# Attention block on one core: order of the first loads, place of the weight splits and of a bias product

## The chip, the cores and the metric

The kernel runs on one core of a Trainium2 chip. The metric is device time in microseconds (us) of one execution. The engines of the core work in parallel, each with its own instruction queue: TensorE (PE, matmul; PEld is its weight load), VectorE (DVE), ScalarE (ACT), GpSimd (POOL) and SyncE (SP), which here issues every DMA. An engine takes its instructions strictly in order; a wait on a semaphore stops everything behind it on that engine. TensorE's granted clock has two levels, 1.2 and 2.4 GHz, shown as 0.50 and 1.00.

## The reference

For each of 16 images of 32 x 32 tokens with 512 channels:

```python
x = ft.reshape(B, N, C)                       # 16, 1024, 512
qkv = x @ w_qkv + b_qkv
q, k, v = split(qkv.reshape(B, N, 8, 3 * 64)) # 8 heads of 64
attn = softmax(einsum('bxhd,byhd->bxyh', q, k) * 64 ** -0.5, axis=2)
res = einsum('bxyh,byhd->bxhd', attn, v).reshape(B, N, 512)
return res @ w_out + b_out + x
```

All data is float32.

## The kernel before

Every float32 operand is split into a high and a low part, `hi` (a rounded copy made by ACT) and `lo` (value minus `hi`), and every product of the projections is three matmuls, hi*hi, hi*lo and lo*hi. With 4 channel tiles of 128, a projection tile takes 12 matmuls (`TERMS`).

The work is laid out by hand on a line of numbered slots (`SLOTS`). A batch (image) has 64 steps, one a slot; a step is 2 key tiles of 128 against 512 queries of one head. Four steps make a unit, two units a head. All engines walk the same slots, and for each slot each engine issues its part of the work that is listed there. Batch 0 starts at slot -8 (`BEGIN_SLOT`); its first step is slot 0. What belongs to a slot:

- "ring" tiles: row-max matmuls (L574, reduced on DVE in L809) and the transposition of the maxima (L582, `shift_rows` L819), in two PSUM banks;
- "fill" tiles, in the two PSUM banks 3 and 7: the qk projection of a head and token half (`("qk", h, half)`), the v projection of a token tile (`("v", group, t)`), the transposes of the outputs (L564) and the output projection. `banks_in_turn` gives a fill the bank that is free first, and `claim` makes PE wait until the tile that used the bank before has been read (`BEFORE_IN_BANK`);
- `step_scores` of the next step (L606, L608), ACT's two exponentials per key tile (L708, L709), the low part `p_lo` of the probabilities on POOL (L471) or DVE (L828), and `step_pv` of the step before (L628 to L632), which sums into PSUM bank 6 (`PV_BANK`).

In slots -8 and -7 stand qk(0,0) and qk(0,1), head 0 and token halves 0 and 1; in -6 v tile 0, in -5 the first row-max tile (it reads `q_hi_hi`, whose upper partitions a DMA copies, L409, when ACT has written the lower ones, L691), v tiles 1 and 2 and a second row-max tile; in -4 v tiles 3 and 4, in -3 and -2 qk(1,0) and v tile 5, in -1 v tile 6, the scores of step 0 and the bias product; from slot 0 on the steps run.

Ahead of the slots lies the loading. SP issues, in this order, weight part 0 (4 tiles of 128 x 512, 256 KB each), the 4 tiles of x's first token half, weight part 1, x's second half, the biases (`qk_bias`, two `v_bias`, `out_bias`), weight part 2 and part 3 (w_out), the first 3 x tiles of batch 1; then it walks the slots and issues the copies of q_hi and k. Parts 0 to 3 share 8 places in `o_heads`, so that parts 2 and 3 wait until the low part of part 0 and of part 1 is made. ACT makes the high parts and DVE the low parts: part 0 and x, then part 1 (these ahead of the slots), part 2 in slot -5, part 3 and the value bias in slot -4. A whole part is waited for at once (one semaphore a part), and x by token half. DVE first fills `k_shift` and `q_shift` (three memsets, L741, L742, L747), and PE and DVE's first splits stand behind these. In slot -1 PE multiplies the value bias through w_out (L500 to L502, 12 matmuls into bank 6) and waits (L505) until DVE has added the result to `out_bias` (L771). `out_bias` is first used by POOL in slot 54.

Of the kernel before, what the change touches and what calls it, by code (L numbers as in the profile page):

```python
# [6 lines left out]
P = 128  # L7
BATCH, HEIGHT, WIDTH, CH = 16, 32, 32, 512
TOKENS = HEIGHT * WIDTH
HEADS, DIM = 8, 64  # L10
# [41 lines left out]


# [70 lines left out]
def rank(w):  # L124
# [6 lines left out]
    if kind == "v":  # L131
# [5 lines left out]
             "o_transpose": TOKEN_TILES, "project": TOKEN_TILES}  # L137
# [16 lines left out]
EMPTIED_AFTER = {"qk": 1.7, "v": 1.0, "project": 1.1, "o_transpose": 0.8}  # L154
# [58 lines left out]
def attention_block(nc: bass.Bass, x, xT, w_qkv, b_qkv, w_out, b_out, out):  # L213
# [6 lines left out]
    with ExitStack() as ctx:  # L220
# [34 lines left out]
        stage = o_heads  # L255
# [12 lines left out]
        weights_in = [sem(f"weights_in{k}") for k in range(W_PARTS)]  # L268
        consts_in = sem("consts_in")
        w_hi_done = sem("w_hi_done")  # L270
        w_lo_done = sem("w_lo_done")
        bias_product = sem("bias_product")
        bias_split = sem("bias_split")
        bias_ready = sem("bias_ready")
        consts_ready = sem("consts_ready")
        fixed_ready = sem("fixed_ready")
        first_x_loaded = [sem(f"first_x_loaded{k}") for k in range(HALVES)]
# [11 lines left out]
        first_x_lo_done = sem("first_x_lo_done")  # L289
# [11 lines left out]
        zeroed = sem("zeroed")  # L301

# [22 lines left out]
        def stage_slot(part, c):  # L325
            return (part * CH_TILES + c) % TOKEN_TILES
# [29 lines left out]
        def x_arrived(engine, b, n):  # L356
            if b == 0:
                engine.wait_ge(first_x_loaded[n // CH_TILES], 16 * CH_TILES)
# [5 lines left out]
        def _(sp):  # L364
# [3 lines left out]
            def weight_loads(part):  # L368
                for c in range(CH_TILES):
                    slot = stage_slot(part, c)  # L370
                    if part >= 2:

                        sp.wait_ge(w_lo_done, (part - 2) * CH_TILES + c + 1)
                    src = w_view[:, c, part * HALF:(part + 1) * HALF] if part < 3 else wo_view[:, c, :]
                    sp.dma_start(stage[:, slot, :], src).then_inc(weights_in[part], 16)

            def x_load(b, n):
                half, c = divmod(n, CH_TILES)
                src = xT[b, c * P:(c + 1) * P, half * HALF:(half + 1) * HALF]
                if b == 0:  # L380
                    sp.dma_start(x_stage(b, n), src).then_inc(first_x_loaded[half], 16)
                else:

                    sp.wait_ge(first_x_lo_done, X_PARTS)
# [3 lines left out]
            weight_loads(0)  # L388
            for n in range(CH_TILES):
                x_load(0, n)  # L390
            weight_loads(1)
            for n in range(CH_TILES, X_PARTS):
                x_load(0, n)
            with nc.allow_non_contiguous_dma(reason="biases, once"):
                sp.dma_start(qk_bias[:, :], b_qkv.rearrange("(h e) -> e h", e=QKV)[0:P, :]).then_inc(consts_in, 16)
# [60 lines left out]
        def _(pool):  # L456
# [3 lines left out]
                                    base=0, pattern=[[-1, P]], channel_multiplier=1).then_inc(consts_ready, 1)  # L460

# [12 lines left out]
            def y_bias(b, t):  # L474
                if b == 0 and t == 0:
                    pool.wait_ge(bias_ready, 1)
# [15 lines left out]
        def _(pe):  # L492
            pe.wait_ge(consts_ready, 2)
            pe.wait_ge(fixed_ready, 1)

            def bias_through_w_out():

                pe.wait_ge(bias_split, CH_TILES)
                for c in range(CH_TILES):
                    nc.tensor.matmul(psum[:, PV_BANK, :], bias_hi[:, c, :], wout_hi[:, c, :], start=c == 0, stop=False)  # L500
                    nc.tensor.matmul(psum[:, PV_BANK, :], bias_hi[:, c, :], wout_lo[:, c, :], start=False, stop=False)
                    last = nc.tensor.matmul(psum[:, PV_BANK, :], bias_lo[:, c, :], wout_hi[:, c, :], start=False,  # L502
                                            stop=c == CH_TILES - 1)
                last.then_inc(bias_product, 1)
                pe.wait_ge(bias_ready, 1)  # L505
# [10 lines left out]
            def terms_of(w):  # L516
# [5 lines left out]
                if w[0] == "v":  # L522
# [3 lines left out]
                    def v_cols(weights):  # L526
# [3 lines left out]
                                       v_cols(wqkv_hi), v_cols(wqkv_lo))  # L530
                slot = w[1] % O_SLOTS
# [8 lines left out]
            def fill(b, w, first, last):  # L540
                if first == 0:
                    claim(b, w)
                    if b == 0:
                        wait(pe, w_lo_done, CH_TILES * weights_for(w))
                    if w[0] == "project":
                        wait_work(pe, done, b, ("o_transpose", w[1]))
                    else:
                        half = w[2] if w[0] == "qk" else w[2] // Q_TILES
                        if b == 0:
                            wait(pe, first_x_lo_done, CH_TILES * (half + 1))  # L550
                        else:
# [84 lines left out]
            for g, batches in SLOTS:  # L636
# [14 lines left out]
                if g == -1:  # L651
                    bias_through_w_out()
# [254 lines left out]
```

## Time and profile before

| | |
|---|---|
| three timed runs | 3899.39, 3899.88 and 9526.74 us, median 3899.88 |
| the profiled execution | 3898.04 us, span 3896.3 us |
| PE, ACT, DVE, POOL busy | 98%, 78%, 69%, 51% of the span |
| granted TensorE clock, mean | 0.999 |

The third timed run stands apart from the other two; the profiled execution agrees with those. Times in the rows are in us from the start of the span. A busy PE includes the tails of pipelined matmuls: a matmul is shown with some 0.39 us although one starts every 0.23 us.

### The profile page before, as it was taken

The numbers are of one execution on the slowest core, as the hardware profiler recorded it, in microseconds if no ns is written. First come the engines' busy times: TensorE is split into PE (matmuls) and PEld (weight loads), VectorE is DVE, ScalarE is ACT, GpSimd is POOL, SyncE is SP. The second block draws the span as 40 slices with busy tenths as digits, with TensorE's granted clock in tenths as the row PEclk, the third lists the DMA queues.
The fourth block names the chain that finished last, engine by engine and source line by source line (L and its number), as shares of the span: only waits on it lengthen the run. The fifth ranks groups of instructions, "written<-read, shape, count | busy, mean of one in ns | idle before, by whom it ended". The sixth has DMA issues, their size and how long they took to land.

```text
span 3896.3 us, 97290 instructions
## 1 busy us (share of the span) xinstructions
PE 3821.6 (98%) x39180; PEld 3138.6 (81%) x39180; DVE 2674.6 (69%) x4387; ACT 3023.8 (78%) x5141; POOL 1982.4 (51%) x1022
## 2 busy tenths in 40 slices
PE   7999999999999999999999999999999999999998
PEld 5888788887888878888888888878888788787886
DVE  6776667666676676667766676676766766766665
ACT  6887878778787787877878788787887877878776
POOL 2454544545445464454644546455454544545444
PEclk9999999999999999999999999999999999999999
DMA  3021111211112121121211211112111110111111
GB/s 93 20 54 43 55 47 26 58 37 55 47 26 64 34 55 47 26 66 29 56 47 29 69 26 53 47 35 65 26 53 47 45 56 25 51 49 43 50 26 52
DMA packets 100723, 178.50 MB, mean 46 GB/s; under 512 B 16192, under 2 KB 16192, under 8 KB 100288
## 3 DMA queue, kind: packets, MB, share of 16 engines
q1 hardware_dynamic: 100288, 172.29, 16.0%
q8 instruction: 323, 5.29, 0.6%
q14 instruction: 112, 0.92, 0.1%
HBM read 71.57 MB, written 33.55 MB: 27 GB/s over the span
## 4 chain that ended last, share of the span: by engine, by line
PE 89%; ACT 3%; issue 2%; POOL 2%; DVE 2%; DMA 1%; SPq 0%; ACTq 0%; DVEq 0%; POOLq 0%
PE psum L555 36%; PE psum L574 13%; PE psum L606 11%; PE psum L608 11%; PE psum L628 6%; PE psum L632 6%; PE psum L630 5%; PE psum L564 1%; POOL xT_lo L465 1%; ACT p_hi L709 1%; POOL p_lo L471 1%; DVE max_parts L809 1%; PE psum L582 1%; ACT p_full L708 1%; ACT q_hi_hi L691 0%
## 5 line engine op out<-in xcount | busy, mean ns | idle before, releaser
L471 POOL TENSOR_TENSOR p_lo<-p_full,p_hi 128x1024 f16<-128x1024 f32 x768 | 1646.7, 2144 | 1739.2 <-ACT p_hi L709 1739.2
L708 ACT ACTIVATE p_full<-psum,prob_bias 128x512 f32<-128x512 f32 x2048 | 1429.5, 698 | 633.7 <-PE psum L608 624.0
L809 DVE TENSOR_REDUCE max_parts<-psum 128x1 f32<-128x512 f32 x2048 | 1377.1, 687 | 708.7 <-PE psum L574 702.6
L709 ACT ACTIVATE p_hi<-psum,prob_bias 128x512 f16<-128x512 f32 x2048 | 1425.9, 696 | 0.0
L628 PEld LDWEIGHTS psum<-v_parts,p_hi 128*128 128x128 f16 x8192 | 744.2, 98 | 239.5 <-issue 149.7
L574 PE MATMUL psum<-k_lo_hi,q_hi_hi 128*128 128x512 f32 x2048 | 850.3, 436 | 14.2 <-DMA q_hi_hi<-q_hi_hi 6.4
L628 PE MATMUL psum<-v_parts,p_hi 128*128 128x65 f16 x8192 | 858.2, 193 | 4.3 <-POOL p_lo L471 2.7
L630 PE MATMUL psum<-v_parts,p_hi 128*128 128x64 f16 x8192 | 852.1, 192 | 0.0
L632 PE MATMUL psum<-v_parts,p_lo 128*128 128x65 f16 x8192 | 849.7, 194 | 0.0
L606 PE MATMUL psum<-q_hi_hi,k_lo_hi 128*128 128x512 f32 x2048 | 807.4, 394 | 19.4 <-DVE q_shift L819 16.3
L608 PE MATMUL psum<-q_shift,k_shift 128*128 128x512 f32 x2048 | 802.3, 392 | 0.0
L630 PEld LDWEIGHTS psum<-v_parts,p_hi 128*128 128x128 f16 x8192 | 753.6, 97 | 2.5
L632 PEld LDWEIGHTS psum<-v_parts,p_lo 128*128 128x128 f16 x8192 | 754.1, 97 | 0.0
L606 PEld LDWEIGHTS psum<-q_hi_hi,k_lo_hi 128*128 128x128 f32 x2048 | 385.6, 188 | 110.7 <-DVE q_shift L819 22.2
L608 PEld LDWEIGHTS psum<-q_shift,k_shift 128*128 128x128 f32 x2048 | 385.6, 188 | 68.2
L574 PEld LDWEIGHTS psum<-k_lo_hi,q_hi_hi 128*128 128x128 f32 x2048 | 387.6, 189 | 65.3 <-issue 13.7
L555 PE MATMUL psum<-xT_hi,wqkv_hi 128*128 128x512 f32 x1024 | 409.3, 400 | 13.8 <-DVE xT_lo L765 13.5
L555 PE MATMUL psum<-xT_lo,wqkv_hi 128*128 128x512 f32 x1024 | 403.5, 394 | 0.0
L828 DVE TENSOR_TENSOR p_lo<-p_full,p_hi 128x1024 f16<-128x1024 f32 x256 | 337.7, 1319 | 95.4 <-ACT p_hi L709 91.5
L555 PE MATMUL psum<-xT_hi,wqkv_lo 128*128 128x512 f32 x1024 | 401.3, 392 | 0.0
L819 DVE SCALAR_TENSOR_TENSOR q_shift<-psum,identity 4x512 fp32r<-4x512 f32 x256 | 173.7, 679 | 277.0 <-PE psum L582 273.5
L555 PE MATMUL psum<-wqkv_hi,xT_hi 128*128 128x256 f32 x1024 | 290.5, 284 | 9.6 <-POOL xT_lo L465 7.3
(66 smaller groups left out, 4714.9 us busy)
## 6 DMA issues: line engine op xcount, KB each, us to landing
q_hi_hi<-q_hi_hi SPq DMA_DIRECT2D x256, 128.0 KB, 2.2
k_shift<-k_lo_hi SPq DMA_DIRECT2D x256, 128.0 KB, 2.2
y_tile<-in_x SPq DMA_DIRECT2D x125, 256.0 KB, 2.7
result<-y_tile SPq DMA_DIRECT2D x125, 256.0 KB, 2.0
x_in<-in_xT SPq DMA_DIRECT2D x121, 256.0 KB, 2.9
o_heads<-in_L_conv_w_qkv SPq DMA_DIRECT2D x12, 256.0 KB, 4.4
p_full<-in_xT SPq DMA_DIRECT2D x4, 256.0 KB, 5.1
o_heads<-in_L_conv_w_out SPq DMA_DIRECT2D x4, 256.0 KB, 3.2
```

The lines of the kernel that those rows point to most:

```text
L471: nc.gpsimd.tensor_tensor(p_lo[:, g % LO_SLOTS, :, :], p_full[:, g % 2, :, :], p_hi[:, g % HI_SLOTS, :, :], ALU.subtract).then_inc(p_lo_re ...
L555: matmul = nc.tensor.matmul(bank(b, w)[:, 0:width], stationary, moving, start=n == 0, stop=n == TERMS - 1)
L574: nc.tensor.matmul(bank(b, w), q_hi_hi[:, h % 2, q0:q0 + P], k_lo_hi[:, h % 2, k_half * HALF:(k_half + 1) * HALF], start=True, stop=True). ...
L606: nc.tensor.matmul(scores(g, n), k_lo_hi[:, h % 2, keys], q_hi_hi[:, h % 2, cols], start=True, stop=False)
L608: nc.tensor.matmul(scores(g, n), k_shift[:, h % 2, keys], q_shift[:, h % 2, cols], start=False, stop=True).then_inc(scores_ready, 1)
L628: nc.tensor.matmul(pv[:, qt, :], hi, v_parts[:, kt, h, DIM:DIM + PV_W], start=kt == 0 and qt == 0, stop=False, skip_group_check=True)
L630: nc.tensor.matmul(pv[:, qt, 0:DIM], hi, v_parts[:, kt, h, 0:DIM], start=False, stop=False, skip_group_check=True)
L632: last = nc.tensor.matmul(pv[:, qt, :], lo, v_parts[:, kt, h, DIM:DIM + PV_W], start=False, stop=kt == TOKEN_TILES - 1, skip_group_check=True)
L708: nc.scalar.activation(p_full[:, g % 2, n, :], scores(g, n), ACT.Exp, scale=SCALE, bias=prob_bias[:, :])
L709: nc.scalar.activation(p_hi[:, g % HI_SLOTS, n, :], scores(g, n), ACT.Exp, scale=SCALE, bias=prob_bias[:, :]).then_inc(exp_done, 1)
L809: nc.vector.reduce_max(max_parts[:, u % 2, q_tile, k_half:k_half + 1], bank(b, w), AX.X).then_inc(done["row_max"], 1)
L828: nc.vector.tensor_tensor(p_lo[:, g % LO_SLOTS, :, :], p_full[:, g % 2, :, :], p_hi[:, g % HI_SLOTS, :, :], ALU.subtract).then_inc(p_lo_re ...
```

## The change

- SP's loads alternate: tile c of weight part 0, tile c of x's first half; then `qk_bias`, x's second half, part 1, part 2, the other biases. w_out is loaded in the slots, after the copies of qk(0,1), into `y_tile` and a place of `x_in`, and waits for the low part of x's second half. The first x tiles of batch 1 are loaded at slot 0 and wait for the low part of w_out.
- Every load has its semaphore; ACT, DVE and, for qk(0,0), PE take weight and x tiles one by one.
- Part 1 is split inside the slots, after qk(0,0) has been read. Parts 2 and 3 are copied by ACT two tiles a slot in slots -5 to -2, the value bias in slot -1; POOL makes their low parts.
- POOL does the three memsets of the shift rows.
- The bias product is a fill tile in slot 10 of batch 0, in one of the two fill banks; DVE adds it to `out_bias` there. PE's wait for it is gone.

```diff
+BIAS_SLOT = 10
 def fills_of_slot(b, c):
+    if b == 0 and c == BIAS_SLOT:
+        parts.append((("bias", 0), 0, TERMS))
-EMPTIED_AFTER = {"qk": 1.7, "v": 1.0, "project": 1.1, "o_transpose": 0.8}
+EMPTIED_AFTER = {"qk": 1.7, "v": 1.0, "project": 1.1, "o_transpose": 0.8, "bias": 1.1}
...
-        def stage_slot(part, c):
-            return (part * CH_TILES + c) % TOKEN_TILES
+        def stage(part, c):
+            if part < 3:
+                return o_heads[:, (part * CH_TILES + c) % TOKEN_TILES, :]
+            return y_tile[:, c, :] if c < Y_SLOTS else x_in[:, 1, :]
...
         @block.sync
-            def weight_loads(part):
-                for c in range(CH_TILES):
-                    if part >= 2:
-                        sp.wait_ge(w_lo_done, (part - 2) * CH_TILES + c + 1)
+            def weight_load(part, c):
+                if part == 2:
+                    sp.wait_ge(w_lo_done[0], c + 1)
+                if part == 3:
+                    sp.wait_ge(first_x_lo_done[1], CH_TILES)
             def x_load(b, n):
-                    sp.wait_ge(first_x_lo_done, X_PARTS)
+                    sp.wait_ge(w_lo_done[3], CH_TILES)
-            weight_loads(0)
-            for n in range(CH_TILES):
-                x_load(0, n)
-            weight_loads(1)
+            for c in range(CH_TILES):
+                weight_load(0, c)
+                x_load(0, c)
+            with nc.allow_non_contiguous_dma(reason="biases, once"):
+                sp.dma_start(qk_bias[:, :], b_qkv.rearrange("(h e) -> e h", e=QKV)[0:P, :]).then_inc(qk_bias_in, 16)
             for n in range(CH_TILES, X_PARTS):
                 x_load(0, n)
+            for c in range(CH_TILES):
+                weight_load(1, c)
+            for c in range(CH_TILES):
+                weight_load(2, c)
...
-            weight_loads(2)
-            weight_loads(3)
-            for n in range(X_SLOTS):
-                x_load(1, n)
             for g, batches in SLOTS:
+                if g == 0:
+                    for n in range(X_SLOTS):
+                        x_load(1, n)
                     for w in completed_in_slot(b, c):
                         if w[0] == "qk":
                             copy_hi(b, w[1], w[2])
+                        if b == 0 and w == ("qk", 0, 1):
+                            for k in range(CH_TILES):
+                                weight_load(3, k)
         @block.gpsimd
+            nc.gpsimd.memset(k_shift[0:DIM, :, :].bitcast(f32), 0.0).then_inc(zeroed, 1)
+            nc.gpsimd.memset(q_shift[0:DIM, :, :].bitcast(f32), 0.0)
+            pool.wait_ge(zeroed, 1)
+            nc.gpsimd.memset(k_shift[0:Q_TILES, :, :].bitcast(f32), 1.0).then_inc(shift_rows_ready, 1)
+            for part in range(2, W_PARTS):
+                for c in range(CH_TILES):
+                    pool.wait_ge(w_hi_done, part * CH_TILES + c + 1)
+                    hi, lo = weight_part(part, c)
+                    nc.gpsimd.tensor_tensor(lo, stage(part, c), hi.bitcast(f32), ALU.subtract).then_inc(w_lo_done[part], 1)
+            pool.wait_ge(consts_in, 48)
+            for c in range(CH_TILES):
+                pool.wait_ge(w_hi_done, W_PARTS * CH_TILES + c + 1)
+                nc.gpsimd.tensor_tensor(bias_lo[:, c, :], v_bias[:, c:c + 1].broadcast_to([P, P]), bias_hi[:, c, :].bitcast(f32),
+                                        ALU.subtract).then_inc(bias_split, 1)
         @block.tensor
-            def bias_through_w_out():
...
-                last.then_inc(bias_product, 1)
-                pe.wait_ge(bias_ready, 1)
             def fill(b, w, first, last):
                 if first == 0:
                     claim(b, w)
-                    if b == 0:
-                        wait(pe, w_lo_done, CH_TILES * weights_for(w))
+                    if b == 0 and w != ("qk", 0, 0):
+                        for part in range(weights_for(w)):
+                            wait(pe, w_lo_done[part], CH_TILES)
+                    if w[0] == "bias":
+                        pe.wait_ge(bias_split, CH_TILES)
                 for n, (stationary, moving) in list(enumerate(terms_of(w)))[first:last]:
+                    if b == 0 and w == ("qk", 0, 0) and n % 3 == 0:
+                        wait(pe, w_lo_done[0], n // 3 + 1)
+                        wait(pe, first_x_lo_done[0], n // 3 + 1)
             def step_scores(g):
+                if g == 0:
+                    pe.wait_ge(shift_rows_ready, 1)
-                if g == -1:
-                    bias_through_w_out()
         @block.scalar
-            weights_hi(0)
-            for n in range(X_PARTS):
+            for c in range(CH_TILES):
+                weight_hi(0, c)
+                x_hi(0, c)
+            for n in range(CH_TILES, X_PARTS):
                 x_hi(0, n)
-            weights_hi(1)
-            act.wait_ge(consts_in, 64)
+            act.wait_ge(qk_bias_in, 16)
             for g, batches in SLOTS:
-                if g == BEGIN_SLOT + 3:
-                    weights_hi(2)
-                if g == BEGIN_SLOT + 4:
-                    weights_hi(3)
-                    value_bias_hi()
...
                         if w[0] == "qk":
                             qk_hi(b, w)
+                        if b == 0 and w == ("qk", 0, 0):
+                            for c in range(CH_TILES):
+                                weight_hi(1, c)
...
+                if BEGIN_SLOT + 3 <= g < BEGIN_SLOT + 7:
+                    for n in range(2 * (g - BEGIN_SLOT - 3), 2 * (g - BEGIN_SLOT - 2)):
+                        weight_hi(2 + n // CH_TILES, n % CH_TILES)
+                if g == BEGIN_SLOT + 7:
+                    value_bias_hi()
         @block.vector
-            nc.vector.memset(k_shift[0:DIM, :, :].bitcast(f32), 0.0).then_inc(zeroed, 1)
-            nc.vector.memset(q_shift[0:DIM, :, :].bitcast(f32), 0.0)
...
-            nc.vector.memset(k_shift[0:Q_TILES, :, :].bitcast(f32), 1.0).then_inc(fixed_ready, 1)
...
-            weights_lo(0)
+            for c in range(CH_TILES):
+                weight_lo(0, c)
+                dve.wait_ge(x_hi_done, c + 1)
...
-            weights_lo(1)
...
+            dve.wait_ge(shift_rows_ready, 1)
             for g, batches in SLOTS:
-                if g == BEGIN_SLOT + 3:
-                    weights_lo(2)
-                if g == BEGIN_SLOT + 4:
-                    weights_lo(3)
-                    value_bias_lo()
...
+                        if b == 0 and w == ("qk", 0, 0):
+                            for c in range(CH_TILES):
+                                weight_lo(1, c)
...
-                if g == -1:
-                    bias_of_output()
...
+                        elif w[0] == "bias":
+                            bias_of_output(b, w)
```

## Rows read from the trace of the kernel before

**Rows 1.** The page: the span; shares of the chain that ended last

```profile
span 3896.3 us, 97290 instructions
...
PE 89%; ACT 3%; issue 2%; POOL 2%; DVE 2%; DMA 1%; SPq 0%; ACTq 0%; DVEq 0%; POOLq 0%
```

**Rows 2.** Windows: length, busy us (instructions) by engine, PEclk, DMA share, GB/s

```profile
10.00:11.00 1.00, 0.00 (x0) 0.00 (x0) 0.69 (x2) 1.00 (x3) 0.00 (x0) 1.00 1.05 402
29.00:30.00 1.00, 0.00 (x0) 0.00 (x0) 0.00 (x0) 0.00 (x0) 0.00 (x0) 0.50 0.81 160
90.00:3800.00 3710.00, 3674.38 (x37850) 3023.74 (x37851) 2562.33 (x4205) 2912.03 (x4949) 1917.89 (x984) 1.00 0.16 44
```

**Rows 3.** Chain that ended last, in order of time: start, us, what

```profile
8.59 6.83 DMA x_in<-in_xT
...
22.82 7.90 DMA q_hi_hi<-q_hi_hi
...
37.58 2.40 DVE wout_lo L753 x4
39.99 0.79 DVE oT_lo L758 x4
```

**Rows 4.** The page: DMA issues, count, KB of each, median us to landing

```profile
q_hi_hi<-q_hi_hi SPq DMA_DIRECT2D x256, 128.0 KB, 2.2
```

**Rows 5.** PE's timeline: start, us, line, operation, count, idle before, releaser

```profile
13.51 0.63 PE L555 MATMUL psum<-xT_lo,wqkv_hi 128*128 128x512 f32 x1
13.94 0.63 PE L555 MATMUL psum<-xT_hi,wqkv_lo 128*128 128x512 f32 x1
...
31.41 0.41 PE L555 MATMUL psum<-wqkv_hi,xT_hi 128*128 128x256 f32 x1
...
35.80 0.63 PE L574 MATMUL psum<-k_lo_hi,q_hi_hi 128*128 128x512 f32 x2
37.64 0.39 PE L555 MATMUL psum<-wqkv_hi,xT_hi 128*128 128x256 f32 x1 [1.21 <-DVE v_parts L783]
...
40.61 0.39 PE L574 MATMUL psum<-k_lo_hi,q_hi_hi 128*128 128x512 f32 x1
...
49.06 0.40 PE L606 MATMUL psum<-q_hi_hi,k_lo_hi 128*128 128x512 f32 x1
...
50.22 0.39 PE L500 MATMUL psum<-wout_hi,oT_hi 128*128 128x512 f32 x1
...
52.72 0.39 PE L502 MATMUL psum<-wout_hi,oT_lo 128*128 128x512 f32 x1
53.88 0.50 PE L574 MATMUL psum<-k_lo_hi,q_hi_hi 128*128 128x512 f32 x1 [0.78 <-DVE out_bias L771]
...
61.99 0.20 PE L628 MATMUL psum<-v_parts,p_hi 128*128 128x65 f16 x1
...
3861.07 0.66 PE L564 MATMUL psum<-identity,o_heads 128*128 128x128 f32 x4 [0.97 <-DVE oT_lo L776]
```

**Rows 6.** Timelines of DVE and ACT, same columns

```profile
1.22 1.76 DVE L741 MEMSET k_shift<- 64x2048 f32 x1 [1.22 <-PEq L894]
...
9.66 2.18 ACT L661 CAST xT_hi<-p_full 128x512 fp32r<-128x512 f32 x4 [1.14 <-DMA p_full<-in_xT]
...
19.61 0.68 ACT L691 ACTIVATE q_hi_hi<-psum,qk_bias 64x512 fp32r<-64x512 f32 x1
...
21.15 0.75 DVE L792 SCALAR_TENSOR_TENSOR k_lo_hi<-psum,qk_bias,k_lo_hi 64x512 fp32r<-64x512 f32 x1 [0.15 <-ACT k_lo_hi L693]
...
3860.32 1.29 DVE L776 TENSOR_TENSOR oT_lo<-psum,oT_hi 128x512 fp32r<-128x512 f32 x2 [4.21 <-ACT oT_hi L682]
```

**Rows 7.** POOL's groups by line: busy us, mean ns, idle before, releaser

```profile
L471 POOL TENSOR_TENSOR p_lo<-p_full,p_hi 128x1024 f16<-128x1024 f32 x768 | 1646.7, 2144 | 1739.2 <-ACT p_hi L709 1739.2
L465 POOL TENSOR_TENSOR xT_lo<-x_in,xT_hi 128x512 fp32r<-128x512 f32 x120 | 177.9, 1491 | 60.9 <-ACT xT_hi L661 60.8
...
L457 POOL MEMSET identity<- 128x128 f32 x1 | 0.2, 205 | 0.3 <-POOLq L894 0.3
```

More of the change, by code:

```diff
@@ L288, in attention_block @@
         x_lo_done = sem("x_lo_done")
-        first_x_lo_done = sem("first_x_lo_done")
+        first_x_lo_done = [sem(f"first_x_lo_done{k}") for k in range(HALVES)]
         done = {kind: sem(f"{kind}_done") for kind in PER_BATCH}
@@ L301, in attention_block @@
         zeroed = sem("zeroed")
+        shift_rows_ready = sem("shift_rows_ready")
         block = ctx.enter_context(nc.Block())
@@ L475, in y_bias @@
                 if b == 0 and t == 0:
-                    pool.wait_ge(bias_ready, 1)
+                    wait_work(pool, done, 0, ("bias", 0))
                 wait(pool, y_loaded[t], 16 * (b + 1))
@@ L494, in _ @@
             pe.wait_ge(fixed_ready, 1)
-            def bias_through_w_out():
[L498 to L503, printed above, removed]
-                last.then_inc(bias_product, 1)
-                pe.wait_ge(bias_ready, 1)
             def claim(b, w):
@@ L548, in fill @@
                         half = w[2] if w[0] == "qk" else w[2] // Q_TILES
-                        if b == 0:
-                            wait(pe, first_x_lo_done, CH_TILES * (half + 1))
-                        else:
+                        if b == 0 and w != ("qk", 0, 0):
+                            for k in range(half + 1):
+                                wait(pe, first_x_lo_done[k], CH_TILES)
+                        elif b > 0:
                             wait(pe, x_lo_done, x_number(b - 1, CH_TILES * (half + 1)))
@@ L661, in x_hi, with weight_hi @@
                 nc.scalar.copy(x_part(n)[0], x_stage(b, n)).then_inc(x_hi_done, 1)
-            def weights_hi(part):
-                act.wait_ge(weights_in[part], 16 * CH_TILES)
-                for c in range(CH_TILES):
-                    nc.scalar.copy(weight_part(part, c)[0], stage[:, stage_slot(part, c), :]).then_inc(w_hi_done, 1)
+            def weight_hi(part, c):
+                act.wait_ge(weights_in[part][c], 16)
+                nc.scalar.copy(weight_part(part, c)[0], stage(part, c)).then_inc(w_hi_done, 1)
             def value_bias_hi():
-                act.wait_ge(consts_in, 64)
+                act.wait_ge(consts_in, 48)
                 act.wait_ge(fixed_ready, 1)
@@ L743, in _ @@
             nc.vector.memset(v_parts[:, :, :, 2 * DIM:V_WIDTH], 1.0)
             nc.vector.memset(zeros, 0.0)
-            nc.vector.memset(prob_bias[:, :], PROB_BIAS)
-            dve.wait_ge(zeroed, 1)
-            nc.vector.memset(k_shift[0:Q_TILES, :, :].bitcast(f32), 1.0).then_inc(fixed_ready, 1)
-            def weights_lo(part):
-                for c in range(CH_TILES):
-                    dve.wait_ge(w_hi_done, part * CH_TILES + c + 1)
-                    hi, lo = weight_part(part, c)
-                    nc.vector.tensor_tensor(lo, stage[:, stage_slot(part, c), :], hi.bitcast(f32), ALU.subtract).then_inc(w_lo_done, 1)
@@ L755, in value_bias_lo @@
-            def value_bias_lo():
-                for c in range(CH_TILES):
-                    dve.wait_ge(w_hi_done, (W_PARTS * CH_TILES) + c + 1)
-                    nc.vector.tensor_scalar(bias_lo[:, c, :], bias_hi[:, c, :].bitcast(f32), v_bias[:, c:c + 1], -1.0,
-                                            ALU.subtract, ALU.mult).then_inc(bias_split, 1)
-            weights_lo(0)
-            for n in range(X_PARTS):
+            nc.vector.memset(prob_bias[:, :], PROB_BIAS).then_inc(fixed_ready, 1)
@@ new lines, in weight_lo @@
+            def weight_lo(part, c):
+                dve.wait_ge(w_hi_done, part * CH_TILES + c + 1)
+                hi, lo = weight_part(part, c)
+                nc.vector.tensor_tensor(lo, stage(part, c), hi.bitcast(f32), ALU.subtract).then_inc(w_lo_done[part], 1)
+            for c in range(CH_TILES):
+                weight_lo(0, c)
+                dve.wait_ge(x_hi_done, c + 1)
+                hi, lo = x_part(c)
+                nc.vector.tensor_tensor(lo, x_stage(0, c), hi.bitcast(f32), ALU.subtract).then_inc(first_x_lo_done[0], 1)
@@ L763, in _ @@
+            for n in range(CH_TILES, X_PARTS):
                 dve.wait_ge(x_hi_done, n + 1)
                 hi, lo = x_part(n)
-                nc.vector.tensor_tensor(lo, x_stage(0, n), hi.bitcast(f32), ALU.subtract).then_inc(first_x_lo_done, 1)
-            weights_lo(1)
-            dve.wait_ge(consts_in, 64)
-            def bias_of_output():
-                dve.wait_ge(bias_product, 1)
-                nc.vector.tensor_tensor(out_bias[:, :], psum[:, PV_BANK, :], out_bias[:, :], ALU.add).then_inc(bias_ready, 1)
+                nc.vector.tensor_tensor(lo, x_stage(0, n), hi.bitcast(f32), ALU.subtract).then_inc(first_x_lo_done[1], 1)
@@ L773, in transposed_lo, with bias_of_output @@
+            dve.wait_ge(qk_bias_in, 16)
+            def bias_of_output(b, w):
+                dve.wait_ge(consts_in, 48)
+                wait_work(dve, ready, b, w)
+                nc.vector.tensor_tensor(out_bias[:, :], bank(b, w), out_bias[:, :], ALU.add).then_inc(done["bias"], 1)
             def transposed_lo(b, w):
```

28 lines of the change are left out of this document (13 added, 15 removed).

## The prediction

> **What bounds the kernel now.** I read the page first [rows 1]: TensorE (PE) holds 89% of the chain of waits over the span of 3896.3 us. Then the windows: from 90 to 3800 us PE is busy 3674 of 3710 us [rows 2], so no edit to this stretch can give much, and whatever moves the start of it moves the end by the same amount. What is left is the head, before PE runs without gaps, and the tail. The diff edits only the head, up to slot 10 of batch 0, but its new entry in the bank plan reaches the tail.
>
> The chain of waits in order of time shows the head [rows 3]. The last x tile of batch 0, the sixteenth load, lands at 8.59 + 6.83 = 15.42. The next long piece is the copy of q_hi to the upper partitions: issued at 22.82, landing 7.90 us later, at 30.72, against a median of 2.2 us [rows 4]. PE's first row-max matmul waits for it (30.85). The copy is late twice: q_hi is ready at 19.61 + 0.68 = 20.3 [rows 6], but SP stands in the w_out loads, waiting for w_lo of part 1, and then issues the x loads of batch 1; so the copy queues behind 4 w_out and 3 x loads. After that wait the granted clock is 0.50 [rows 2], the lower level of 1.2 GHz: the 24 matmuls of v tiles 1 and 2 take 35.80 - 31.41 = 4.39 us, while the 24 of tiles 3 and 4 take 40.61 - 37.64 = 2.97 us [rows 5].
>
> **The change part by part.**
>
> *Load order, first matmuls.* Eight loads still precede the last tile of x's first half, so that still lands near 9.66 [rows 6]. Then only one copy (2.18/4 = 0.55 us) and one subtraction (2.40/4 = 0.60 [rows 3]) remain, and 3 of qk(0,0)'s matmuls. At 0.43 us each, the spacing at the start of before [rows 5], they end near 12.4. ACT and DVE have spare time in between, as the earlier tiles were split on landing. This alone gives nothing, as the next term is later.
>
> *x's second half ahead of weight part 1.* It becomes loads 9 to 12, four fewer ahead. At 402 GB/s [rows 2] one 256 KB load takes 0.65 us, so it lands at 15.42 - 2.6 = 12.8. Copy and subtraction: 14.0. qk(0,1) runs 14.0 to 16.7 at 0.227 us per matmul, the full-clock spacing of the bias product's 12 ((52.72 - 50.22)/11, [rows 5]), or to 19.2 at 0.43. ACT meanwhile: q and k of qk(0,0), 1.4 us, to 14.8; the four part-1 copies to 17.0 (the last tile lands by 15.42, again the sixteenth load); q and k of qk(0,1) to 18.4. DVE: k and q low parts of qk(0,0) at 0.75 each to 16.3, four subtractions to 18.75, k of qk(0,1) to 19.5, q to 20.25. PE: v(0,0) waits for the subtractions, 18.8 to 20.3. So the first row max can run at 20.3 and v tile 1, which needs DVE's 20.25, at 20.6, if the copy is there.
>
> *The copy.* q_hi(0,0) is ready near 14.1, but SP first issues w2, v_bias and out_bias: five 256 KB transfers behind the sixteenth load, 15.42 + 5 x 0.65 = 18.7, then the copy's 128 KB: about 19.1. Bounds: issued at 15 with the median 2.2, 17.2; issued at 15.7 with before's worst 7.9, 23.6. I take 19.1, since the transfers ahead have fallen to what is left of those five; then it isn't last. v tile 1 starts at 20.6 in place of 31.41: **-10.8 us**.
>
> *Clock.* With no wait of 6 us ahead of them, the 24 matmuls cost 2.97 in place of 4.39: **-1.4 us**. Bounds: 0 to -1.4.
>
> *DVE's w_out and bias splits go to GpSimd.* They held DVE 2.40 + 0.79 us from 37.58, to 40.77 [rows 3]; PE's next row-max tile ran at 40.61, so DVE was behind only by the queued row max (0.6 us): 40.77 + 0.6 against 40.61 + 0.4. **-0.3 us** (0 to -0.7). The rest was cover: PE was in v tiles 3 and 4.
>
> *Bias product.* It leaves slot -1, where it held PE from 50.22 to 53.88 [rows 5], 3.66 us, of them 0.9 waiting for DVE's out_bias. It returns in slot 10 as 12 x 0.227 = 2.73, with no wait on the result: **-0.9 us** (0 if slot 10 meets a stall of its own, -1.2 if it covers one).
>
> *GpSimd.* Three memsets of 2048 columns cost DVE 1.76 each [rows 6] and held its first subtraction. On GpSimd 128 columns took 0.205 [rows 7], 1.6 ns each at most: 3.3 us each, 9.9 in all from 1.5, so 11.4; by p_lo's 2.144 us per 1024, 14.4. DVE first waits for them after its last x subtraction, at 14.0: 0 to 0.4, taken as 0. Eight weight splits at 1.49 (xT_lo, same shape [rows 7]), from about 24.6, are paced by ACT's copies, two a slot in slots -5 to -2, and end near 38; four quarter-size bias splits end near 40. Behind them in GpSimd's queue is p_lo of step 0, 2.14 us, so about 43. PE needs it at its first PV matmul: 61.99 [rows 5] less 12.5 less 3.66 = 45.8. Nothing on the path.
>
> The Trainium skill (GPSIMD Engine Reference, 4.1 Engine selection) advises against this: two-input elementwise work belongs on VectorE, GpSimd being about half as fast. The rows are harsher, 1.49 against 0.60 us, 2.5 times. By the page's factor the eight splits would take 9.6 us, by the rows 11.9; the sum is the same by either, since both end ahead of 45.8.
>
> *New waits.* SP's x loads for batch 1 wait for GpSimd's w_out splits, near 38; behind them on SP stands the copy of qk(1,1), more than 10 us later. The w_out loads follow the copies of qk(0,1) (issue near 19.5) and land near 24, ahead of ACT's part-3 copies in slot -3 (near 33). ACT's four bias copies, a quarter of a weight tile each, now stand ahead of exp of step 0 and delay it by 2.2 us at most; the scores that need its PSUM banks stand on PE behind fills of slot 0 (18 matmuls in before): nothing.
>
> *Tail.* The bias tile takes one turn of the two fill banks, which swaps them afterwards. By the planner's rule only batch 15 comes out otherwise: the third output transpose now shares its bank with the second, not the first. In before it starts at 3861.07, as the first low part ends [rows 5]; the two low parts take 1.29 us from 3860.32 [rows 6], so it waits to 3861.6: **+0.6 us** (0 to 0.6).
>
> **Sum.** -10.8 - 1.4 - 0.3 - 0.9 + 0.6 = -12.8 us. The profiled execution took 3898.04 (3896.3 span, 1.7 around it), hence 3885.2. It was 1.8 below the median shown, 3899.88; on the median's scale the forecast is 3887.0.
>
> **Rivals.**
> - *The head gets a new wait.* If the copy lands at 23.6, or loads don't land in issue order, so that the tiles bunch and x's second half stays at 15.42, v tile 1 starts 1.4 to 3.3 later. Or qk(0,1) runs at half clock: it ends at 19.2, q's low part 20.25 becomes 22.1, and v tile 1 is 1.5 later. For: PE idles between tiles, and before's first matmuls ran at 0.43. Against: the idle stretches are under 2 us, and the matmul at 37.64, after 1.21 us of idle, is followed by full-clock ones [rows 5]. Gain 8 to 11: 3890. Chance 0.20.
> - *GpSimd meets DVE.* By a mechanism of this kernel each of GpSimd's eight splits could wait out one DVE operation, 0.6 us: 4.8 us, p_lo of step 0 ends near 48, 2 us after 45.8: 3889. Against: in this stretch DVE mostly reads PSUM. Chance 0.05. The Trainium skill (SBUF — State Buffer, Who interferes with whom) states such a rule, for a DVE operation with two SBUF inputs against a GpSimd one that reads SBUF. No row here isolates it.
> - *Slower.* GpSimd's splits become the bound. Place: p_lo of step 0 ahead of the first PV. The whole gain is lost when 24.6 + 8t + 1.5 + 2.14 (eight weight splits, four quarter-size ones, p_lo) passes 45.8 + 12.8 = 58.6, at t = 3.8 us; at t = 5 the PV is 22.4 late, net +9.6: 3909.5. Against: 1.49 measured 120 times [rows 7]. Chance 0.02.
> - *It does nothing.* The steady stretch absorbs an earlier start because it isn't PE that paces it: 3899. Against: [rows 2]; it would take 12 us of PE idle, where 36 are spread over 3710. Chance 0.04.
>
> **Numbers.** The forecast has 0.69. With the first two rivals and the bounds above, the best sum is -10.8 - 1.4 - 0.7 - 1.2 = -14.1 and the worst -7.5 + 0.6 = -6.9. The worst on the median's scale gives 3893, the best on the profiled execution's own scale 3883.9: the range is 3883 to 3893. A measurement of this kernel can tell about 2% (78 us) from no change; all cases lie within it: same 0.98, faster 0.01, slower 0.01.
>
> **What would show it.** Right: first row max near 20.5, the copy landing before it, v tiles 1 and 2 in about 3 us, first scores (49.06 less 12.5) near 36.6, no bias matmuls before slot 10, first PV near 46, tail transpose 0.6 later. Wrong: a wait of GpSimd's p_lo ahead of the first PV; a granted clock of 0.50 after 14 us; the first row max waiting for the copy beyond 21.

## Result and profile after

The changed kernel takes 3888.82 us (median of 11 runs, 3886.38 to 3891.0), the kernel before 3899.88; the ratio is 0.9972, interval [0.9963, 0.998], so 11.1 us less. One of the 11 runs of the kernel before took 9526.74 us; the median hardly depends on it. The profiled execution took 3886.38 us, span 3884.5: 11.8 us less span than before. The page still gives PE the chain [rows 1]:

```profile
span 3884.5 us, 97349 instructions
...
PE 89%; ACT 3%; issue 2%; POOL 2%; DVE 2%; DMA 0%; SPq 0%; ACTq 0%; DVEq 0%
```

The chain of waits of the head, in order of time (start, us, what), has lost the 7.90 us of the copy of q_hi [rows 3], and the splits of w_out are gone from it:

```profile
5.19 6.07 DMA y_tile<-in_xT
...
11.94 2.74 DVE xT_lo L790 x4
...
14.81 4.59 PE psum L583 x12
...
19.42 0.68 ACT q_hi_hi L719
...
20.13 0.69 ACT k_lo_hi L721
...
20.85 0.76 DVE k_lo_hi L817
...
21.63 0.76 DVE q_shift L820
...
22.43 3.14 PE psum L583 x24
```

The chain now runs through x's second half (its low parts end at 14.67), qk(0,1), its high and low parts on ACT and DVE, and so to v tile 1. The windows (columns as in [rows 2]) show qk(0,1) mostly at the lower granted clock, and DMA engines busy throughout while their rate falls:

```profile
14.00:16.00 2.00, 1.19 (x5) 1.05 (x6) 1.29 (x2) 1.95 (x4) 0.00 (x0) 0.96 1.05 391
16.00:18.00 2.00, 2.00 (x6) 1.54 (x6) 1.94 (x4) 1.43 (x3) 0.00 (x0) 0.50 1.09 367
18.00:20.00 2.00, 1.69 (x6) 0.93 (x5) 1.43 (x3) 0.58 (x1) 0.00 (x0) 0.69 1.00 230
```

PE's timeline, columns as in [rows 5], with the rows that answer to those:

```profile
19.69 0.36 PE L583 MATMUL psum<-wqkv_hi,xT_hi 128*128 128x256 f32 x1 [0.31 <-DVE wqkv_lo L780]
...
21.66 0.50 PE L602 MATMUL psum<-k_lo_hi,q_hi_hi 128*128 128x512 f32 x1 [0.31 <-DVE k_lo_hi L817]
22.43 0.38 PE L583 MATMUL psum<-wqkv_hi,xT_hi 128*128 128x256 f32 x1 [0.27 <-DVE q_shift L820]
...
25.41 0.63 PE L602 MATMUL psum<-k_lo_hi,q_hi_hi 128*128 128x512 f32 x2
...
27.25 0.39 PE L583 MATMUL psum<-wqkv_hi,xT_hi 128*128 128x256 f32 x1 [1.21 <-DVE v_parts L808]
...
31.74 0.49 PE L583 MATMUL psum<-xT_hi,wqkv_hi 128*128 128x512 f32 x1
...
38.44 0.40 PE L636 MATMUL psum<-q_hi_hi,k_lo_hi 128*128 128x512 f32 x1
...
47.70 0.20 PE L658 MATMUL psum<-v_parts,p_hi 128*128 128x65 f16 x1
...
79.32 0.28 PE L583 MATMUL psum<-wqkv_hi,xT_hi 128*128 128x256 f32 x1
...
3846.64 1.07 PE L592 MATMUL psum<-identity,o_heads 128*128 128x128 f32 x8
3849.27 0.66 PE L592 MATMUL psum<-identity,o_heads 128*128 128x128 f32 x4 [1.56 <-DVE oT_lo L801]
```

Read against [rows 5] and two more rows of PE's timeline before, these give the whole difference, in order of time. Before:

```profile
91.22 0.27 PE L555 MATMUL psum<-wqkv_hi,xT_hi 128*128 128x256 f32 x1
...
3859.04 1.07 PE L564 MATMUL psum<-identity,o_heads 128*128 128x128 f32 x8
```

| term | forecast | profiled execution | from |
|---|---|---|---|
| start of v tile 1 | -10.8 | -8.98 | 22.43 for 31.41 |
| its 24 matmuls at the full clock | -1.4 | -1.41 | 2.98 for 4.39 |
| splits of w_out off DVE | -0.3 | -0.23 | on to the first scores, 38.44 for 49.06, in all -10.62 |
| bias product | -0.9 | -1.28 | first scores to the v tile at 79.32 (before: 91.22): 40.88 for 42.16 |
| steady stretch | 0 | -0.5 | to the first output transpose, 3846.64 for 3859.04 |
| third transpose | +0.6 | +0.60 | 2.63 after the first for 2.03 |
| sum | -12.8 | -11.8 | |

POOL's timeline (columns as in [rows 6]) has the moved work:

```profile
1.42 1.80 POOL L473 MEMSET k_shift<- 64x2048 f32 x1
...
26.71 2.53 POOL L482 TENSOR_TENSOR wqkv_lo<-o_heads,wqkv_hi 128x512 fp32r<-128x512 f32 x2 [20.00 <-ACT wqkv_hi L693]
...
40.34 1.48 POOL L486 TENSOR_TENSOR oT_lo<-v_bias,oT_hi 128x128 fp32r<-128x128 f32 x4
42.70 2.14 POOL L498 TENSOR_TENSOR p_lo<-p_full,p_hi 128x1024 f16<-128x1024 f32 x1 [0.87 <-ACT p_hi L737]
```

p_lo of step 0 waits for ACT's exponential, not for the splits ahead of it, and ends at 44.84, 2.9 us before the first PV: GpSimd is nowhere on the path of the head.

### The profile page after: what moved, and what is told of

Its sections match the earlier page's. It is cut to its first block, busy times and chain, and to the rows that moved or that the text cites. A ratio compares the mean times of both kernels' runs of the same rounds, so it can differ in the third digit from the quotient of the medians.

```text
span 3884.5 us, 97349 instructions
## 1 busy us (share of the span) xinstructions
PE 3823.3 (98%) x39180; PEld 3137.7 (81%) x39180; DVE 2665.2 (69%) x4372; ACT 3021.0 (78%) x5141; POOL 2000.6 (52%) x1037
## 4 chain that ended last, share of the span: by engine, by line
PE 89%; ACT 3%; issue 2%; POOL 2%; DVE 2%; DMA 0%; SPq 0%; ACTq 0%; DVEq 0%
PE psum L583 36%; PE psum L602 13%; PE psum L636 11%; PE psum L638 11%; PE psum L658 6%; PE psum L662 6%; PE psum L660 5%; PE psum L592 1%; POOL xT_lo L492 1%; ACT p_hi L737 1%; POOL p_lo L498 1%; DVE max_parts L834 1%; PE psum L610 1%; ACT p_full L736 1%; ACT q_hi_hi L719 1%
```

## Experiments

The variants ran five rounds beside the kernel before, whose median was then 3898.3 to 3899.3. "First scores" is the start of step 0's first score matmul, "tail" the time from the first output transpose of the last batch to the end of the span, both of the one profiled execution.

| kernel | median us | ratio, interval | first scores | tail |
|---|---|---|---|---|
| changed (runs above) | 3888.82 | 0.9972 [0.9963, 0.998] | 38.44 | 37.86 |
| after_again | 3887.0 | 0.9969 [0.9958, 0.9981] | 38.74 | 41.56 |
| queue_only | 3891.65 | 0.9982 [0.9973, 0.9991] | 42.3 | 38.05 |
| pairs_undone | 3889.6 | 0.9975 [0.9966, 0.9985] | 39.5 | 41.64 |
| w1_first | 3888.92 | 0.9976 [0.9967, 0.9986] | 40.95 | 39.35 |
| bias_late_only | 3897.53 | 0.9997 [0.9989, 1.0006] | 49.69 | 37.82 |
| splits_on_dve | 3889.74 | 0.9979 [0.997, 0.9987] | 40.09 | 41.74 |
| zeroes_on_dve | 3886.0 | 0.9969 [0.9959, 0.998] | 37.99 | 39.39 |
| kept_warm | 3886.09 | 0.9969 [0.9956, 0.9981] | 37.91 | 41.53 |
| copies_first | 3885.57 | 0.9966 [0.9954, 0.9978] | 37.33 | 37.78 |
| tie_oldest | 3883.99 | 0.9962 [0.995, 0.9975] | 37.95 | 36.22 |
| best | 3884.63 | 0.9964 [0.9951, 0.9976] | 38.12 | 36.15 |
| best_warm | 3883.99 | 0.9962 [0.995, 0.9975] | 37.42 | 36.93 |

The intervals of all but bias_late_only overlap; a step of 0.3 to 2 us is therefore read from the traces.

**after_again**, the changed kernel unaltered.

> The changed kernel once more, unedited, for a second trace and a spread. Theory: the head is set by TensorE's clock in qk(0,1), which ran at half level from 15.8 us to 19.2 us in the first trace; if that differs between executions, first scores will lie between 36.9 us (full clock throughout qk(0,1)) and 39 us, while everything from first scores on repeats within 0.3 us. Rival: the head repeats within 0.3 us (first scores at 38.4) and executions differ somewhere in the long middle.

Its head agrees to 0.3 us, as the rival had it, though by another way: qk(0,1) ran at the full clock, and v(0,0) behind it from 19.9 on at 0.50, so that the 36.9 us which the theory had for a full clock in qk(0,1) didn't come. Its span is 3.8 us longer, and 3.70 of that is the tail, not the middle (last section).

**queue_only**, the kernel before with one move, later w_out and x loads.

```diff
-            weight_loads(3)
-            for n in range(X_SLOTS):
-                x_load(1, n)
...
                             copy_hi(b, w[1], w[2])
+                        if b == 0 and w == ("qk", 0, 1):
+                            weight_loads(3)
+                            for n in range(X_SLOTS):
+                                x_load(1, n)
```

> The kernel before with one edit: w_out and the first x of batch 1 are loaded after the copies of qk(0,1). Theory (the copy of q_hi stood behind these loads): the copy is issued at 20.3 us and lands near 22.5, the first row max then waits for k's low part, 24.1 us in place of 30.85; DVE's part-2 splits lose their cover and add 0.9; first scores near 41.5 in place of 49.06, the whole near 3892.4. Rival (the new order of the first loads and their use tile by tile brings the gain): no more than 2 us, 3898.

The first scores move from 49.06 to 42.3: 6.8 of the 10.6 us come from this alone (7.6 were expected). What is left on the chain of its head is w_out's own landing and the splits on DVE, ahead of the row max:

```profile
25.71 4.34 DMA o_heads<-in_L_conv_w_out
...
30.72 2.50 DVE wout_lo L754 x4
33.22 0.79 DVE oT_lo L759 x4
```

**pairs_undone and w1_first**: the changed kernel with part 0 loaded whole ahead of x, and with part 1 ahead of x's second half.

```diff
                 weight_load(0, c)
-                x_load(0, c)
+            for c in range(CH_TILES):
+                x_load(0, c)
```

```diff
-            for n in range(CH_TILES, X_PARTS):
-                x_load(0, n)
             for c in range(CH_TILES):
                 weight_load(1, c)
+            for n in range(CH_TILES, X_PARTS):
+                x_load(0, n)
```

> The changed kernel, with the alternation alone undone: four tiles of weight part 0, then four of x's first half, then as changed (x's second half ahead of part 1). Theory (the prediction: the alternation alone gives nothing, as qk(0,1) sets the head): qk(0,0) starts near 8.5 us in place of 5.56 and ends by 13.5, first scores within 0.5 us of 38.4. Rival (the early matmuls of qk(0,0) carry the gain, or change the clock of qk(0,1)): first scores 1.5 us or more away.

> The changed kernel with weight part 1 loaded ahead of x's second half again, pairs kept. Theory: x's second half lands four loads later, about 2.6 us (4 x 0.65), so qk(0,1) starts near 17 in place of 14.8 and ACT's and DVE's chain behind it shifts by about 2: first scores near 40.4, the whole 2 us longer than the changed kernel. Rival (part 1 is needed as early as x, so the two orders are equal): within 0.5 us.

Pairs undone, first scores come 0.8 to 1.1 us later, not at most 0.5: the chain has qk(0,0) start late and run at 0.43 us a matmul, as at the start of before; then q and k's high parts on ACT, part 1's copies and part 1's low parts on DVE all shift.

```profile
9.06 5.36 PE psum L584 x12
...
17.60 2.51 DVE wqkv_lo L781 x4
```

v(0,0) starts at 20.35 for 19.69, 0.66 later; the rest is v(0,0) and the next 24 matmuls partly at half clock. The prediction's "this alone gives nothing, as the next term is later" overlooked that ACT's part-1 copies stand behind q and k of qk(0,0). With part 1 first, x's second half has its low parts at 17.47 for 14.67 and the first scores come 2.2 to 2.5 us later, where about 2 was expected; the medians (3888.92 against 3888.82 and 3887.0) don't show it.

**bias_late_only**, the kernel before with only the bias product in slot 10.

```diff
+    if b == 0 and c == BIAS_SLOT:
+        parts.append((("bias", 0), 0, TERMS))
...
-                if g == -1:
-                    bias_through_w_out()
```

> The kernel before with one edit: the bias product as a fill of slot 10 in a fill bank, its wait in slot -1 gone. Theory: 3.66 us less before the first PV (61.99 becomes 58.3), 2.4 us given back in slot 10 (first v tile of group 1 at 89.95 in place of 91.22), 0.6 us lost in the tail by the bank of the third output transpose of batch 15: 0.7 us shorter in all. Rival (PE makes up the 0.9 us of waiting elsewhere, or slot 10 has room to hide all 12 matmuls): 0 or -3 us at the v tile.

The time alone decides nothing (the interval holds 1). The trace does: first scores to first PV took 9.20 us for 12.93 before, from the first scores to the v tile of slot 10 40.82 for 42.16, a net 1.34 less as in the changed kernel (1.28), and the tail is 0.56 longer.

**splits_on_dve and zeroes_on_dve**: the changed kernel with the splits of parts 2 and 3 and of the bias, or the three memsets, back on DVE.

```diff
-                    nc.gpsimd.tensor_tensor(lo, stage(part, c), hi.bitcast(f32), ALU.subtract).then_inc(w_lo_done[part], 1)
...
+                if BEGIN_SLOT + 3 <= g < BEGIN_SLOT + 7:
+                    for n in range(2 * (g - BEGIN_SLOT - 3), 2 * (g - BEGIN_SLOT - 2)):
+                        weight_lo(2 + n // CH_TILES, n % CH_TILES)
...
```

```diff
-            nc.gpsimd.memset(k_shift[0:DIM, :, :].bitcast(f32), 0.0).then_inc(zeroed, 1)
...
+            nc.vector.memset(k_shift[0:DIM, :, :].bitcast(f32), 0.0).then_inc(zeroed, 1)
```

> The changed kernel with the low parts of parts 2 and 3 and of the value bias on DVE again, two tiles a slot where ACT copies them. Theory of the prediction: 0.3 us. Rival: DVE, which row max and shift rows stand on, loses cover in slots -4 and -3, where two splits of 0.6 us come between row-max parts: first scores 1.3 us later (39.7 in place of 38.4).

> The changed kernel with the three memsets of the shift rows on DVE again. Theory: DVE's first split waits until 7 us, its eight splits of 0.65 us then end near 12.7 in place of 10.8, x's second half near 15.4 in place of 14.7: first scores 0.8 us later, about 39.2. Rival (the prediction's: cover, 0 us): within 0.2.

From v tile 1 to the first scores splits_on_dve takes 17.21 us (22.88 to 40.09), the changed kernel 16.01. The rival's price was right: in the new schedule the splits stand between row maxima on DVE, as its chain of waits shows.

```profile
36.08 1.20 DVE wout_lo L769 x2
37.28 0.61 DVE max_parts L830
...
39.21 1.20 DVE wout_lo L769 x2
...
41.83 0.76 DVE q_shift L816
```

The memsets cost nothing on either engine, where 0.8 us was expected: qk(0,0) starts at 8.91 instead of 5.56, and its end at 13.7 is still ahead of x's second half. The first scores even come 0.5 to 0.8 us sooner, as at 37.91 in kept_warm (next), because qk(0,1) ran at the full clock in this execution.

**kept_warm**: idle matmuls (extra work, nothing of it is read) keep PE busy before, within and behind qk(0,0).

```diff
+            keep_warm(9)
...
+                    if b == 0 and w == ("qk", 0, 0) and n % 3 == 2:
+                        keep_warm((2, 0, 0, 8)[n // 3], n // 3)
...
```

> The changed kernel with idle matmuls added on PE, into the bank of PV before its first use and read by nobody: 9 on the identity at the start, 2 between the first and second channel tile of qk(0,0), 8 behind qk(0,0) and 1 behind qk(0,1). Theory (qk(0,1) is last because PE's clock fell to half in it): qk(0,1) runs at 0.23 us per matmul and ends near 17.6 in place of 19.2, v tile 1 starts near 20.9 in place of 22.4, first scores near 36.9, 1.5 us off the whole and less spread between executions. Rival (DVE's splits of part 1 set the start of v tile 0 and all behind it): no more than 0.3 us.

qk(0,1) stays at the full clock, v tile 1 starts at 22.00 and the first scores come 0.5 us sooner, not 1.5: the clock of qk(0,1) is one of three things that end close together. With it gone, the copy of q_hi is last. PE's timeline:

```profile
19.66 0.36 PE L592 MATMUL psum<-wqkv_hi,xT_hi 128*128 128x256 f32 x1 [1.67 <-DVE wqkv_lo L793]
...
21.69 0.47 PE L615 MATMUL psum<-k_lo_hi,q_hi_hi 128*128 128x512 f32 x1 [0.37 <-DMA q_hi_hi<-q_hi_hi]
22.00 0.28 PE L592 MATMUL psum<-wqkv_hi,xT_hi 128*128 128x256 f32 x1
```

**copies_first**: kept_warm, with part 2 and the value and output biases loaded behind the copies (late_bias_loads issues the three bias DMAs).

```diff
-            for c in range(CH_TILES):
-                weight_load(2, c)
...
                             copy_hi(b, w[1], w[2])
+                        if b == 0 and w == ("qk", 0, 0):
+                            for k in range(CH_TILES):
+                                weight_load(2, k)
...
+                            late_bias_loads()
```

> The kernel with the idle matmuls of kept_warm (TensorE at its full clock through the second query and key tile; the idle matmuls are extra work and write nothing that is read), but the loads of the third weight part stand behind the copies of qk(0,0) in SP's queue, and the loads of v_bias and out_bias behind those of w_out, so that only what was issued before 12 us is ahead of the copy of q_hi(0,0). Theory (the first row max waits last for this copy, 7.04 us after its issue, because 1 MB of weights and the bias pieces are ahead of it): the copy lands before 19 us, the first row max follows the last matmul of v(0,0) at once, 21.3 instead of 21.69, the second value tile 21.6 instead of 22.00, the first scores 37.5 instead of 37.91, and the time is 0.4 us below kept_warm's 3886.1. Rival (the queue is not what is late; low weights from VectorE, which end near 19.6, set v(0,0) and all behind it, and another input of the row max ends at the same time): row max still 21.6 to 21.8, first scores 37.9. Second rival (the later third weight part comes late for the value tiles): first scores later than 37.9, at most by the 2.6 us that its 1 MB takes.

As expected, the first row max follows v(0,0) at once, at 21.19, v tile 1 at 21.42, first scores 0.58 us sooner at 37.33. The DMA issues from 14 to 17 us (count, KB, us to landing) show the cause, first in kept_warm, then here:

```profile
q_hi_hi<-q_hi_hi SPq DMA_DIRECT2D x1, 128.0 KB, 7.0
```

```profile
q_hi_hi<-q_hi_hi SPq DMA_DIRECT2D x1, 128.0 KB, 2.2
```

What now starts v(0,0) is the chain of part 1:

```profile
15.25 1.67 ACT wqkv_hi L709 x3
16.93 2.51 DVE wqkv_lo L796 x4
...
19.68 1.67 PE psum L595 x12
```

**tie_oldest, best, best_warm**: the changed kernel with another rule for the bank plan, that with the loads of copies_first, and that with the idle matmuls too.

```diff
+    taken = dict.fromkeys(FILL_BANKS, 0)
...
-            banks[b, w] = min(FILL_BANKS, key=lambda k: free[k])
+            banks[b, w] = min(FILL_BANKS, key=lambda k: (free[k], taken[k]))
+            taken[banks[b, w]] = len(banks)
```

> The changed kernel with one rule of the bank plan changed: of two fill banks free at the same time the one taken longer ago is given. v tile 3 then waits for tile 1 in place of tile 2, and the third output transpose of batch 15 for the first in place of the second. Theory: 0.4 us less at v tile 3 (its wait of 1.21 us becomes 0.8), 0.6 us less in the tail (third transpose 2.03 us after the first in place of 2.63): 1.0 us in all. Rival for the tail (the wait returns at the next tile, since project tiles change their banks too): nothing in the tail.

> The changed kernel with both repairs that the runs suggest and no extra work: a tie between equally free banks goes to the one taken longest ago (as in tie_oldest), and the third weight part and the value and output biases are loaded behind the copies of q_hi and k (as in copies_first). Theory: the tail is that of tie_oldest (36.2 us from its first transpose to the end), the head gains up to 0.4 us where TensorE's clock is full through qk(0,1), and nothing where it is not, as the copy then is not last: 3883.5 to 3884.0, against 3884.0 of tie_oldest and 3887.0 of the changed kernel. Rival: the later loads make a wait of their own in the head, 3885 to 3887.

> The kernel best with the idle matmuls of kept_warm before and within the first query and key tile (extra work, nothing of it is read). Theory: the head is that of copies_first (first scores near 37.5), the tail that of tie_oldest (36.2 us): 3883.0 to 3883.6. Rival (the granted clock of the tail falls again, as it did in kept_warm with a tail of 41.5 us): 3885 to 3888 in the median.

With the tie broken by age the third transpose is back at 2.03 us after the first, with before's wait of about 0.96 (PE of tie_oldest):

```profile
3845.78 1.07 PE L594 MATMUL psum<-identity,o_heads 128*128 128x128 f32 x8
3847.81 0.66 PE L594 MATMUL psum<-identity,o_heads 128*128 128x128 f32 x4 [0.96 <-DVE oT_lo L803]
...
3865.22 0.47 PE L585 MATMUL psum<-wout_hi,oT_hi 128*128 128x512 f32 x1 [0.42 <-DVE oT_lo L803]
```

The tail is 1.64 us shorter than the changed kernel's, not 0.6: 0.60 comes at the third transpose, and 0.98 at the last line shown, a tile of the output projection. The changed kernel waits 1.40 us there, as before did too (PE of the changed kernel):

```profile
3867.66 0.50 PE L583 MATMUL psum<-wout_hi,oT_hi 128*128 128x512 f32 x1 [1.40 <-DVE oT_lo L801]
```

v tile 3 waits 0.88 us for 1.21, where 0.8 was expected.

The medians of all three lie below those of both kernels; against the two medians of the changed kernel, by 2.4 to 4.8 us, though the intervals overlap. Among the three the runs don't decide; best and best_warm lie 0.4 to 0.6 us above the ranges expected of them. In best qk(0,1) ran mostly at 0.43 us a matmul again (v tile 1 at 22.37), so its early copy, landed after 2.2 us, wasn't last and gave nothing. tie_oldest, one rule in the plan, has the same median as best_warm with its extra matmuls.

## Why the prediction held, and which of its steps failed

The forecast was 3887.0 within 3883 to 3893; 3888.82 is 1.8 us above the forecast and inside the range. Most of the mechanism came as forecast: the copy no longer queues behind w_out and the next x loads, v tiles 1 and 2 run at the full clock, the bias product costs less in slot 10, GpSimd is hidden, and the tail pays 0.60. Not all of its signs came. A granted clock of 0.50 after 14 us, which it had named as a sign of being wrong, is there. The first row max ran at 21.66 for 20.5 (in this trace behind k's low part, not the copy), the first scores at 38.44 for 36.6 and the first PV at 47.70 for 46.

On the scale of the profiled execution the forecast was 3885.2; it took 3886.38. The sum missed by 1.0 us, not by the 1.8 of its first term, because the bias product gave 0.4 and the steady stretch 0.5 more than forecast. The 0.5 has no cause on record: that part is luck.

One term was mis-sized, the first: **v tile 1 at 20.6; it started at 22.43, -8.98 us for -10.8.** Taking the causes away one after the other, first the slow clock (kept_warm), then the copy's queue (copies_first), the runs divide the 1.83 us:

- *0.82, part 1's low parts.* The forecast had the four subtractions end at 18.75 and v(0,0) start at 18.8: they ended at 19.4, and v(0,0) started at 19.69. The four took 2.50 us where 2.45 was taken, DVE's two low parts of qk(0,0) came 0.6 later (ACT had k ready at 15.2, not 14.8, as x's second half landed near 13.3, not 12.8), and PE started 0.25 after the last. In copies_first nothing else is left, and v tile 1 is at 21.42.
- *0.58, the copy.* The forecast had it land at 19.1, ahead of the rest: in kept_warm it was issued at 14.52 and landed 7.0 us later (6.5 in the changed kernel). Five transfers ahead had been priced by bytes at 402 GB/s; the DMA engines of kept_warm moved 214 and 197 GB/s from 18 to 20 and 20 to 22 us at a busy share of 1.01 and 0.96. This step is wrong; the landing at 21.5 was inside its bounds (17.2 to 23.6).
- *0.43, the clock.* This is the part of the first rival that came true. It had 1.5 us for qk(0,1) at half clock; since v(0,0) and the copy end nearly as late, only 0.43 shows (22.43 against 22.00). By itself the early copy gives nothing (best).

The other steps: the clock term (-1.41) was met, and so was the tail (+0.60), in the traces whose clock stayed up there. The forecast has no term for the tail's clock, which cost 1.5 to 3.9 us in six of the nine traces with this bank plan (last section). The DVE term was -0.23 against the schedule before, but it was priced there alone: against DVE doing the same work in the new schedule GpSimd saves 1.2 us. The bias term was -1.28 for -0.9, just past its bound of -1.2. The rival of GpSimd meeting DVE did not come: eight splits took about 1.29 us each, under the 1.49 of [rows 7], beside DVE's 0.62 to 0.69. That is the factor of about two of the Trainium skill (GPSIMD Engine Reference, 4.1 Engine selection). Its advice to leave such work on VectorE would cost 1.2 us here (splits_on_dve), as VectorE stands on the path of the head and GpSimd doesn't. GpSimd's memsets took 1.80 us each, where 3.3 had been scaled up from one of 128 columns; it did no harm, as nothing waits for them before 14 us. The rival by which the steady stretch absorbs an earlier start fell too: of 11.9 us gained by slot 10 all are there at the tail.

Not settled: of the loads ahead of the copy, whether the megabyte of part 2 or the bias pieces cost more, as copies_first moved both; and where in the steady stretch the 0.5 us went.

## What to carry to other kernels

Price a transfer behind others by what the queue really moves, and look which small transfer of the path stands behind bulk that nobody needs yet. When the last arrival is removed, work out the next two as well: here three chains ended within about a microsecond, so the repair of the clock alone showed a third of what was expected of it, and that of the copy alone nothing. A slower engine off the path beat a faster one on it (by 1.2 us here), and a new entry in a planner's table has to be followed to the end of the program.

## What the runs showed of the hardware

The spread of a kernel's runs (3886.38 to 3891.0) has at least one cause: in some executions TensorE's granted clock falls to its lower level in the tail. Of after_again, PE's timeline, then windows:

```profile
3845.81 0.19 PE L658 MATMUL psum<-v_parts,p_hi 128*128 128x65 f16 x1 [1.33 <-POOL p_lo L498]
...
3846.74 1.95 PE L592 MATMUL psum<-identity,o_heads 128*128 128x128 f32 x8
3850.09 1.12 PE L592 MATMUL psum<-identity,o_heads 128*128 128x128 f32 x4 [1.40 <-DVE oT_lo L801]
```

```profile
3846.00:3852.00 6.00, 4.60 (x39) 4.01 (x35) 1.52 (x3) 2.90 (x6) 1.76 (x1) 0.52 0.00 0
...
3870.00:3876.00 6.00, 5.58 (x19) 4.26 (x20) 1.16 (x2) 0.58 (x1) 0.00 (x0) 0.72 0.00 0
```

Eight transposes take 1.95 us for 1.07, and the tail 41.56 us for 37.86. The profiled execution of the changed kernel has the same waits ahead of it, 1.31 us for p_lo at 3845.91, and stays at 1.00: idle time precedes the drop but doesn't decide it alone.

The clock falls at two places, at these first transposes and 20 to 25 us later, and what that costs goes with the bank plan. Nine traces have the plan of the changed kernel. Where the clock fell at both places (after_again, pairs_undone, splits_on_dve, kept_warm) the tail took 41.5 to 41.7 us; where it fell at the second alone (w1_first, zeroes_on_dve) 39.4; where at neither (the changed kernel, copies_first, bias_late_only) 37.8 to 37.9. Five traces have another plan: before, queue_only and the three with the other tie rule. The second drop is in none of them; the first is in queue_only and in best_warm (PE):

```profile
3846.37 1.95 PE L610 MATMUL psum<-identity,o_heads 128*128 128x128 f32 x8
3848.86 0.91 PE L610 MATMUL psum<-identity,o_heads 128*128 128x128 f32 x4 [0.55 <-DVE oT_lo L819]
```

So a shorter wait behind the transposes doesn't keep their clock up. The drop is cheaper there: the third transpose waits 0.55 us in place of 0.96, and the tail is 0.7 to 0.8 us longer than without it (36.93 for 36.2; queue_only 38.05 for 37.26 before). Whether these plans prevent the second drop, or five traces missed it, isn't shown.

The same drop wanders in the head: it took qk(0,1) in the first trace, and v(0,0) in after_again. The granted clock of the windows doesn't tell every slow stretch: in pairs_undone qk(0,0) runs at 0.43 us a matmul from 9.06 to 13.9, and in best qk(0,1) to 18.2, both under a clock shown as 1.00. The spacing of the matmuls tells it, or their number, 8 in 3.00 us where 0.23 us each would give 13 (windows of best):

```profile
15.00:18.00 3.00, 3.00 (x8) 2.32 (x9) 2.58 (x4) 2.39 (x5) 0.00 (x0) 1.00 0.71 175
```

Why the two differ isn't shown.
